# Front loads on one queue, weight maxima reduced apart, fourth batch normalised on GpSimd, third expert's rows gathered alone

### Which function is being tuned?

```python
def _smooth_quant_linear(x, w):                  # per batch: x [256, D], w [O, D]
    s = sqrt(max(amax(|x|, tokens), EPS) / max(amax(|w|, outputs), EPS))
    xs, ws = x / s, w * s
    x_scale, w_scale = rowmax(|xs|) / 127, rowmax(|ws|) / 127
    return round(xs / x_scale) @ round(ws / w_scale).T * x_scale * w_scale.T

def _expert_forward(xe, guw, dw):
    gate, up = split(_smooth_quant_linear(xe, guw))
    return _smooth_quant_linear(silu(gate) * up, dw)

x = x + tanh(g_xattn) * vmap(_expert_forward)(layernorm(x), guw, dw)   # 4 batches, 256 tokens, D 256
h = layernorm(x)                                                        # 1024 tokens
# top-1 routing over 8 experts, capacity 128 each; 256 -> 1024 (gelu) -> 256
x = x + tanh(g_ffn) * moe(h, softmax(h @ w_gate), w1, w2)
```

### What was edited?

The loads of the gate-up weights `cw` leave ScalarE's queue and are interleaved with those of `x` on SyncE's queue, and the small load of the gate matrix `wg` goes behind them. `turn1` and `amax1` are split in a weight half and a token half. Batch 3's normalisation goes from ScalarE to GpSimd, and its token half of `scale1` from ScalarE to VectorE. The rows of expert 2 are gathered by a transfer of their own, and VectorE copies them (`expert_turned(2)`) before it waits for the remaining rows; `split_low(1)` goes behind `expert_in(3)`. The call lists of all engines are put in a new order. Later parts of those lists, with small moves of the same kind, are left out here.

```diff
+            def load_cw(b):
+                sp.dma_start(cw[:, b], ctx_in[b].rearrange("(j p) d -> p j d", p=P)).then_inc(cw_here[b], 16)
+
             load_x(0)
             load_x(1)
+            load_cw(0)
+            load_x(2)
+            load_cw(1)
+            load_x(3)
+            load_cw(2)
+            load_cw(3)
             sp.dma_start(wg[:], w_gate.rearrange("(k p) e -> p k e", p=P)).then_inc(wg_here, 16)
-            load_x(2)
-            load_x(3)
             sp.dma_start(dw[:], down_in.rearrange("b (k p) i -> p b k i", p=P)).then_inc(dw_here, 16)
...
-            sp.dma_start(gr[:, 2:4], sc_rows[:, 2:4]).then_inc(rows_here, 16)
+            sp.dma_start(gr[:, 2:3], sc_rows[:, 2:3]).then_inc(third_here, 16)
+            sp.dma_start(gr[:, 3:4], sc_rows[:, 3:4]).then_inc(rows_here, 16)
...
+            def norm1(b):
+
+                pool.wait_ge(rstd1_ready, b + 1)
+                pool.wait_ge(shift1_ready, b + 1)
+                for j in range(J):
+                    last = nc.gpsimd.tensor_scalar(xn[:, b, j], x[:, b, j], rs1[:, b, j:j + 1], sh1[:, b, j:j + 1],
+                                                   ALU.mult, ALU.add)
+                last.then_inc(late_xn_ready, 1)
...
             rstd1(2)
-            rstd1(3)
             root_1(0)
-            gate_weights(0)
+            deviation1(0)
             root_1(1)
             root_1(2)
+            rstd1(3)
+            norm1(3)
+            deviation1(1)
+            gate_weights(0)
             round1(0, 1)
             round1(0, 0)
             gate_weights(1)
-            deviation1(0)
-            deviation1(1)
             root_1(3)
+            round1(1, 1)
             gate_weights(2)
+            round1(1, 0)
             deviation1(2)
-            round1(1, 0)
-            round1(1, 1)
-            deviation1(3)
-            act_product(0)
-            gate_weights(3)
             round1(2, 1)
             round1(2, 0)
+            act_product(0)
+            deviation1(3)
+            gate_weights(3)
             root_2(0)
...
-            for b in range(B):
-                act.dma_start(cw[:, b], ctx_in[b].rearrange("(j p) d -> p j d", p=P)).then_inc(cw_here[b], 16)
...
             norm1(0)
             norm1(1)
             norm1(2)
-            norm1(3)
+            scale1(0, 0)
             scale1(0, 1)
-            scale1(0, 0)
+            scale1(1, 0)
             scale1(1, 1)
-            scale1(1, 0)
             scale1(2, 1)
+            scale1(2, 0)
             quantise1(0, 1)
             quantise1(0, 0)
-            scale1(2, 0)
+            quantise1(1, 1)
+            quantise1(1, 0)
             move_row1(0)
-            quantise1(1, 1)
             move1(0)
-            quantise1(1, 0)
-            scale1(3, 0)
             scale1(3, 1)
             quantise1(2, 1)
+            quantise1(2, 0)
             silu(0)
...
+            def amax1w(b):
+
+                dve.wait_ge(t1w_ready, b + 1)
+                mark(nc.vector.tensor_reduce(am1[:, b, K:2 * K], bk[b][:, 1].rearrange("p (k t) -> p k t", k=K),
+                                             AX, ALU.max, apply_absolute_value=True))
+
             def amax1(b):
 
                 dve.wait_ge(t1_ready, b + 1)
-                link(nc.vector.tensor_reduce(am1[:, b], bk[b][:].rearrange("p a (k t) -> p (a k) t", k=K), AX, ALU.max,
-                                             apply_absolute_value=True))
+                link(nc.vector.tensor_reduce(am1[:, b, 0:K], bk[b][:, 0].rearrange("p (k t) -> p k t", k=K),
+                                             AX, ALU.max, apply_absolute_value=True))
                 link(nc.vector.tensor_scalar(am1[:, b], am1[:, b], EPS, None, ALU.max))
                 link(nc.vector.reciprocal(rw1[:, b], am1[:, b, K:2 * K]))
                 nc.vector.tensor_tensor(ra1[:, b], am1[:, b, 0:K], rw1[:, b], ALU.mult).then_inc(ratio1_ready, 1)
+
+            def scale1(b, a):
+
+                dve.wait_ge(scale1_ready, b + 1)
+                for k in range(K):
+                    c = a * K + k
+                    last = nc.vector.tensor_scalar(xs1[:, b, c], bk[b][:, a, k * T:(k + 1) * T], sc1[:, b, c:c + 1],
+                                                   None, ALU.mult)
+                last.then_inc(scaled_last, 1)
...
             stats1(0)
             stats1(1)
+            amax1w(0)
             stats1(2)
-            stats1(3)
+            amax1w(1)
             amax1(0)
             centre_w()
+            amax1w(2)
             amax1(1)
             amax1(2)
+            amax1w(3)
+            stats1(3)
             scales1(0)
             scales1(1)
             amax1(3)
             scales1(2)
+            scale1(3, 0)
             down_amax(0)
             gate_up(0)
             scales1(3)
             amax2(0)
             gate_up(1)
...
-            split_low(1)
...
             expert_in(2)
             hidden_low(0)
+            expert_turned(2)
             expert_in(3)
+            split_low(1)
+            hidden_low(1)
+            dve.wait_ge(third_here, 16)
             dve.wait_ge(rows_here, 16)
             dve.wait_ge(rest_here, 32)
...
-            expert_turned(2)
-            hidden_low(1)
...
+            def turn1_half(b, a, src):
+                for k in range(K):
+                    for j in range(J):
+                        ins = nc.tensor.transpose(bk[b][:, a, k * T + j * P:k * T + (j + 1) * P],
+                                                  src[:, b, j, k * P:(k + 1) * P], ident[:])
+                return ins
+
+            def turn1w(b):
 
                 pe.wait_ge(cw_here[b], 16)
                 if b == B - 1:
                     pe.wait_ge(wgc_ready, 1)
-                for a, src in ((1, cw), (0, xn)):
-                    if a == 0:
-                        pe.wait_ge(xn_ready, b + 1)
-                    for k in range(K):
-                        for j in range(J):
-                            ins = nc.tensor.transpose(bk[b][:, a, k * T + j * P:k * T + (j + 1) * P],
-                                                      src[:, b, j, k * P:(k + 1) * P], ident[:])
-                ins.then_inc(t1_ready, 1)
+                turn1_half(b, 1, cw).then_inc(t1w_ready, 1)
+
+            def turn1(b):
+
+                if b == B - 1:
+                    pe.wait_ge(wgc_ready, 1)
+                if b < B - 1:
+                    pe.wait_ge(xn_ready, b + 1)
+                else:
+                    pe.wait_ge(late_xn_ready, 1)
+                turn1_half(b, 0, xn).then_inc(t1_ready, 1)
...
             fill(3, 0, 6)
+            turn1w(0)
+            fill(3, 0, 3)
+            turn1w(1)
             turn1(0)
+            turn1w(2)
             turn1(1)
             mean_w()
+            fill(3, 0, 2)
             turn1(2)
-            fill(3, 0, 6)
+            turn1w(3)
+            turn2(0, 0)
             turn2(0, 1)
-            turn2(0, 0)
+            fill(3, 0, 4)
             turn2(1, 1)
             turn2(1, 0)
+            turn2(2, 1)
+            turn2(2, 0)
             turn1(3)
             rows1(0)
-            turn2(2, 1)
             turn3(0)
-            turn2(2, 0)
             rows1(1)
...
```

More of the change, by code:

```diff
@@ L185, in gated_smoothquant_moe_kernel @@
         rows_scattered = sem("rows_scattered")
-        rows_here = sem("rows_here")
+        rows_here, third_here = sem("rows_here"), sem("third_here")
         rest_here = sem("rest_here")
@@ L198, in gated_smoothquant_moe_kernel @@
         var1_ready, rstd1_ready, xn_ready = sem("var1_ready"), sem("rstd1_ready"), sem("xn_ready")
-        t1_ready, ratio1_ready = sem("t1_ready"), sem("ratio1_ready")
+        late_xn_ready = sem("late_xn_ready")
+        t1_ready, t1w_ready, ratio1_ready = sem("t1_ready"), sem("t1w_ready"), sem("ratio1_ready")
         scale1_ready = sem("scale1_ready")
@@ L203, in gated_smoothquant_moe_kernel @@
         scaled1, t2_ready = [sem("scaled1x"), sem("scaled1w")], [sem("t2x_ready"), sem("t2w_ready")]
+        scaled_last = sem("scaled_last")
         recip1_ready = sem("recip1_ready")
@@ L422, in _ @@
             gate_weights(1)
-            deviation1(0)
-            deviation1(1)
             root_1(3)
+            round1(1, 1)
             gate_weights(2)
+            round1(1, 0)
             deviation1(2)
-            round1(1, 0)
-            round1(1, 1)
-            deviation1(3)
-            act_product(0)
-            gate_weights(3)
             round1(2, 1)
             round1(2, 0)
+            act_product(0)
+            deviation1(3)
+            gate_weights(3)
             root_2(0)
+            round1(3, 1)
             act_product(1)
-            round1(3, 1)
             round1(3, 0)
@@ L446, in _ @@
             root_2(3)
-            round2(2)
             gate_scale(1)
             gate_scale(2)
+            round2(2)
             rstd2(0)
-            gate_scale(3)
             round2(3)
             scatter(0)
+            gate_scale(3)
             rstd2(1)
```

(70 more changed lines are left out.)

### What did one profiled run look like?

How to read it: one execution, slowest core, us unless ns; L and a number is a source line. 1 busy time by engine, 2 the same in 40 slices (tenths; PEclk the granted TensorE clock), 3 DMA queues, 4 the chain that set the end, 5 groups by cost and what they waited for, 6 DMA issues and landing times.

```text
span 116.7 us, 2279 instructions
## 1 busy us (share of the span) xinstructions
PE 101.5 (87%) x770; PEld 88.0 (75%) x770; DVE 86.3 (74%) x229; ACT 76.2 (65%) x158; POOL 53.9 (46%) x117
## 2 busy tenths in 40 slices
PE   0979679999889889987999969999999999999930
PEld 0459358988557657886999759899999989999820
DVE  5637989899987899981049759969688696939540
ACT  0464789999896989894737739585573739376000
POOL 7858765669968878867730000621030303011041
PEclk9999999999999999999999999999999999999999
DMA  3999998999984903379226999899999900101011
GB/s 73 345 308 323 150 198 314 338 367 373 364 293 89 341 25 139 134 205 336 101 83 205 287 351 323 308 350 280 346 297 361 325 0 0 51 0 45 0 45 45
DMA packets 16074, 24.86 MB, mean 213 GB/s; under 512 B 1352, under 2 KB 13641, under 8 KB 15040
## 3 DMA queue, kind: packets, MB, share of 16 engines
q1 hardware_dynamic: 14208, 21.60, 59.5%
q0 software_dynamic: 768, 2.08, 4.9%
q10 hardware_dynamic: 1088, 1.05, 2.8%
HBM read 20.50 MB, written 4.28 MB: 212 GB/s over the span
## 4 chain that ended last, share of the span: by engine, by line
PE 38%; POOL 14%; DMA 13%; DVE 12%; ACT 11%; issue 7%; SPq 2%; POOLq 1%; DVEq 0%
PE bk L1133 19%; PE bk L1145 10%; POOL slot_rows L406 6%; DMA x<-in_x 6%; DMA gr<-slot_rows 5%; PE bk L1147 5%; DVE am L706 3%; ACT wide_a L519 3%; POOL row L392 2%; DMA slot_rows<-row,slot 2%; ACT wide_b L528 2%; POOL sc L350 2%; PE bk L1159 2%; PE bk L998 1%; DVE am L762 1%
## 5 line engine op out<-in xcount | busy, mean ns | idle before, releaser
L471 POOL DMA_INDIRECT out<-scrow,gr x8 | 8.6, 1075 | 45.9 <-DVE scrow L926 44.5
L1133 PE MATMUL bk<-rows_w,w_sb 128*128 128x128 f32 x192 | 22.8, 275 | 0.9 <-DVE rows_w L916 0.9
L1133 PEld LDWEIGHTS bk<-rows_w,w_sb 128*128 128x128 f32 x192 | 22.1, 192 | 1.3 <-DVE rows_w L916 1.2
L1145 PE MATMUL bk<-w2p,hh 128*128 128x512 f32 x56 | 20.5, 406 | 0.2 <-DVE hl L843 0.2
L831 DVE TENSOR_TENSOR w2p<-w_sb,w2p 128x1024 fp32r<-128x1024 f32 x12 | 14.0, 1218 | 7.9 <-POOL begun L461 6.8
L1147 PE MATMUL bk<-w2p,hl 128*128 128x256 f32 x56 | 15.7, 280 | 0.0
L584 ACT ACTIVATE w2p<-w_sb 128x1024 fp32r<-128x1024 f32 x12 | 12.0, 1048 | 5.4 <-PE bk L1147 5.4
L652 ACT ACTIVATE hh<-bk 128x512 fp32r<-128x512 f32 x16 | 9.5, 592 | 7.1 <-PE bk L1133 7.1
L1145 PEld LDWEIGHTS bk<-w2p,hh 128*128 128x128 f32 x56 | 10.5, 188 | 2.5 <-issue 0.3
L976 PE MATMUL bk<-identb,upper 128*128 128x512 bf16 x26 | 8.2, 437 | 3.0 <-POOL upper L297 3.0
L1147 PEld LDWEIGHTS bk<-w2p,hl 128*128 128x128 f32 x56 | 10.6, 189 | 0.0
(11 more groups left out here) (163 smaller groups left out, 232.2 us busy)
## 6 DMA issues: line engine op xcount, KB each, us to landing
w_sb<-in_w SPq DMA_DIRECT2D x12, 1024.0 KB, 6.4
slot_rows<-empty SPq DMA_DIRECT2D x1, 1068.0 KB, 13.9
cw<-in_ctx_gu ACTq DMA_DIRECT2D x4, 256.0 KB, 5.5
x<-in_x SPq DMA_DIRECT2D x4, 256.0 KB, 4.6
cw<-in_w SPq DMA_DIRECT2D x1, 1024.0 KB, 5.8
out<-row SPq DMA_DIRECT2D x4, 256.0 KB, 2.6
x<-in_w SPq DMA_DIRECT2D x1, 1024.0 KB, 6.1
wide_a<-in_w SPq DMA_DIRECT2D x1, 1024.0 KB, 8.2
```

The costliest lines, as they stand in the source:

```text
L1133: ins = nc.tensor.matmul(HB[e % 2][:, m, n * C:(n + 1) * C], wv[:, k, o:o + P], xgT[:, e % B, k], start=(k == 0), stop=(k == K - 1))
L1145: nc.tensor.matmul(YB[e % 2], hh[:, e % 2, n], w2p[:, e % 2, n].rearrange("p a d -> p (a d)"), start=(n == 0), stop=False)
```

### How long did it take before?

| | before |
|---|---|
| median of 3 runs | 118.71 us |
| the profiled execution's own time | 118.51 us |
| its span | 116.7 us |
| PE, DVE, ACT, POOL busy | 101.5, 86.3, 76.2, 53.9 us |
| granted TensorE clock | 1.00 throughout (its upper level, 2.4 GHz) |

### What was expected?

TensorE was taken to bound the second half, and ScalarE, VectorE and TensorE together the first. Gains of 1.8 + 0.9 + 0.7 = 3.4 us from 118.7 gave 115.3 us, range 112.8 to 118.0.

### Faster or slower?

Faster: a run takes 1.3% less time than it did.

The changed kernel takes 116.91 us (median, 116.69 to 117.16), the kernel before 118.55 us beside it; the ratio is 0.9865, interval 0.9818 to 0.9911. It is faster by 1.6 us, just under half of what was forecast.

What follows compares the result with a forecast made beforehand.

Steps and rivals of the forecast that it cites:

- The step that failed: First half: earlier first scales (1.8 us) and less ScalarE work (0.9 us) let the TensorE-bound second half start earlier.
- The first scales: Front, VectorE's first-batch maxima: token half starts near 8.6 us, scales come some 2.2 us earlier, 1.8 us kept.
- ScalarE's relief: First half: ScalarE loses batch 4's normalisation and half its scalings; of 1.9 us of work perhaps 0.9 reaches the routing.
- The experts' part: Second half: expert 2's copy no longer waits for the last gather; TensorE idles 0.9 us less, 0.7 counted.
- The strongest way to the other side: Fourth batch, statistics and normalisation queued later: if its scaling starts at 25 us instead of 22.69, kernel takes 121.5 us.

Runs made afterwards that it cites:

- the front alone: Changed kernel with expert 2's and 3's rows gathered by one transfer again and VectorE's old order around the gathered rows: 118.68 us, ratio 0.9995.

### Why was the prediction half right?

The kernel takes 116.91 us where 115.3 was forecast, with a range of 112.8 to 118.0: the sign was right, the gain was just under half of it (1.6 us instead of 3.4, a ratio of 0.9865, so within 2%, which had been given 0.29), and it came from another place. The main cause of the measured gain is VectorE's order around the gathered rows. With that order alone in the kernel before, the time fell from 118.71 to 116.66 us (ratio 0.981, interval 0.973 to 0.989); with everything else of the change and the old order, it stayed at 118.68 us (0.9995, interval 0.9962 to 1.0028).

- **The step that failed: 1.8 + 0.9 us of the first half reach the end.** The prediction took what the front gains, and subtracted it from the start of the experts. It asked which engines bound the stretch from 22 to 38 us, and not which list bounds the stretch behind it, from 41 to 58 us. There GpSimd runs powers and scatters one behind the other, and its timeline names no wait for another engine. Its list began 0.33 us earlier than before, though VectorE's routing was 0.62 us ahead. Then the first scatter took 0.11 us longer and one power 0.37 us (1.10 instead of 0.73), each while VectorE ran a comparison that had started shortly before. A short call, `gate_scale(3)`, moved from ahead of the scatters to behind the first two, in the part of the list that the diff leaves out, cost 0.07 us net. The experts began 0.21 us later than before, at 57.65 us. That this list is the bound was shown by taking one indirect DMA of 0.98 us (and half of a batch's rows with it) out of it: the experts began 1.15 us earlier, some 1.0 us of it by the edit, and the time fell from 116.91 to 115.73 us. With the short call put back ahead of the scatters, the power started ahead of the comparison, took 0.73 us again, and the experts began 0.3 us earlier (57.33 against 57.65).
- **The first scales, taken at 2.2 us and entered at 1.8:** 1.35 us for batch 0. VectorE took its token maxima at 9.38 us and not near 8.6, because the third batch's statistics and the second batch's weight maxima stand ahead of them in its list, and the latter waited for TensorE until 8.77 us. Batches 1 and 2 had their scales 1.17 and 1.58 us earlier. For batch 3, whose statistics now stand behind seven reductions and whose normalisation ends on GpSimd at 18.3 us, the scales came only 0.78 us earlier, and VectorE, which now has the extra scaling and the split reductions, brought its row maxima 0.62 us earlier. The direction was right and the size was too large at every step, least at batch 2.
- **ScalarE's relief, entered at 0.9 us:** in part tested. With half of batch 3's scaling put back on ScalarE, everything behind it came 0.73 us later, to the end, and the kernel took 117.5 us. That is one half of the relief; the other, the fourth batch's normalisation on GpSimd, was not put back alone. The 0.9 us were to come on top of the scales' 1.8; both together left 0.62 us at the row maxima of batch 3, so without the relief the front's new order would by this sum have gained nothing there (0.62 less 0.73).
- **The experts' part, entered at 0.7 us:** the mechanism was right, the size was not. The stretch from the first expert product to the first of expert 2 shrank from 11.99 to 10.21 us, 1.78. The wait of 0.88 us ahead of expert 2 is half of it. The other half stood one product earlier: VectorE did both splits of low parts (4.63 us) before the rows and the low parts that expert 0's second product needs, which started 8.09 us behind the first expert product before and 7.30 us after. The prediction read the wait of 0.9 us that the page names, and not the 0.2 us it names beside it nor the gaps around that one.
- **The gather of expert 2's rows by themselves** counted in the prediction as part of that step. It adds 0.12 us in the traces; the order alone reached 116.66 us, order and gather 116.62.
- **The strongest way to the other side**, the fourth batch's scaling at 25 us and so 121.5 us, did not come about: its scaling starts at 21.90 us. By its own numbers it would have given 121.0 us (118.7 plus 25 less 22.69).

### What carries over to other kernels?

A gain in one stage is worth what the next stage's slowest list lets through: before adding up, follow the lead call by call across both traces, or ask in advance which engine runs without a gap between the gain and the end. In an in-order list, a short call that moves behind a long one costs next to nothing if it only stood ahead of it before (0.07 us here); what counts is which call of another engine the ones behind it now meet. And where the busiest engine waits, look at what stands ahead of the releaser in the releaser's own list. Here VectorE waited 1.98 us for rows that only its next calls needed, with the copy of 0.42 us for TensorE behind them:

```profile
68.30 0.22 DVE L947 TENSOR_REDUCE gmax<-gr 128x8 f32<-128x64 f32 x1 [1.98 <-DMA gr<-slot_rows]
...
68.96 0.42 DVE L916 COPY rows_w<-bk 128x256 f32<-128x256 f32 x1
```

### What did the hardware show that I had not expected?

The stretched power depends on one VectorE instruction. `slot_onehot(1)`, a comparison of two operands in SBUF that takes 0.66 us, runs at the same time:

```profile
46.96 0.66 DVE L854 TENSOR_TENSOR wide_b<-near,slot 128x512 f32<-128x512 int32 x1
```

In the three kernels where the power started 0.14 to 0.15 us after this instruction (the changed one, the one with the front alone, the one with the scaling put back) it took 1.10, 1.11 and 1.09 us. In the five where it started before it, it took 0.73 us, though in four of them the two overlapped as well; the VectorE instruction took 0.66 us each time. The Trainium skill, in "SBUF — State Buffer", section "Who interferes with whom", states that a VectorE instruction with two SBUF inputs contends with a GpSimd instruction that reads SBUF, and that the order of issue decides which one blocks. These traces agree for GpSimd: only the power that came second was stretched, by 0.37 us, while the VectorE instruction was not where it came second. That it is the port and not something else at that moment was not tested by itself.

Other calls fit the same picture. The power of the changed kernel started with 0.51 us of the comparison still to run and was stretched by 0.37. The small call at 46.96 us in the kernel with one scatter less started with 0.49 us still to run and took 0.58 us instead of 0.24, 0.34 more. The same call for batch 3 in the changed kernel, at 52.87 us, started with 0.38 us to run and took 0.46 us, 0.22 more. Each time the stretch is some 0.15 us less than what the VectorE instruction had left. The first scatter starts during `slot_onehot(0)` in every trace; it took 1.48 us where 0.35 us of that were left (before) and 1.59 us where 0.47 were left (after), which is the 0.11 us lost there.

The load order on one queue did not bring the first tokens sooner: the first two normalisations end at 7.48 and 9.09 us, against 7.41 and 9.02 before. Both waited last for GpSimd's chain of small calls (four for each batch), as the timeline names it, and not for the loads. The start of the mean over the gate matrix, behind all other front loads, lay between 9.9 and 10.5 us in the traces of kernels with the new load order, and between 9.5 and 10.0 us with the old one. In the execution where it came latest, batch 3's scaling was 0.4 us later.
